# One retention excursion a round, with the state's product in four column groups

## The diff under test

The two calls of `retain` in a round become one, in the place of the second, behind all four masks. The state's product, one full-width matmul for each four heads before, is four matmuls of 32 columns, as the values' products are. One semaphore increment a round stands in place of two.

```diff
-                def retain(m, q):
+                def retain(m):
                     s = m % 2
 
-                    pe.wait_ge(att_ready, m * NR + 2 * q + 2)
-                    heads = range(4 * q, 4 * q + 4)
-                    for k in range(2):
-                        c = q * T + k * P
-                        for r, h in enumerate(heads):
-                            mm(RET_BANK[32 * r:32 * r + 32, c:c + P], Vr[:, 2 * s + k, h, :], Pr1[:, h // 2, k, h % 2],
-                               start=(k == 0), stop=(k == 1), skip_group_check=True)
-
-                    mm(RET_BANK[:, q * T + P:(q + 1) * T], St[:, s, 4 * q:4 * q + 4].rearrange("p h d -> p (h d)"),
-                       Qh[:, s * P:(s + 1) * P], start=False, stop=True, skip_group_check=True).then_inc(ret_ps, 1)
+                    pe.wait_ge(att_ready, (m + 1) * NR)
+                    for q in range(2):
+                        heads = list(enumerate(range(4 * q, 4 * q + 4)))
+                        for k in range(2):
+                            c = q * T + k * P
+                            for r, h in heads:
+                                mm(RET_BANK[32 * r:32 * r + 32, c:c + P], Vr[:, 2 * s + k, h, :], Pr1[:, h // 2, k, h % 2],
+                                   start=(k == 0), stop=(k == 1), skip_group_check=True)
+
+                        for r, h in heads:
+                            last = mm(RET_BANK[32 * r:32 * r + 32, q * T + P:(q + 1) * T], St[:, s, h, :], Qh[:, s * P:(s + 1) * P],
+                                      start=False, stop=True, skip_group_check=True)
+                    last.then_inc(ret_ps, 1)
...
                     fill(h, 0)
                     if h == -1:
                         spread(passes - 1, 1)
-                    if here:
-                        retain(h, 0)
                     if ffn:
                         hidden(h - 2)
                     fill(h, 1)
...
                     fill(h, 2)
                     if here:
-                        retain(h, 1)
+                        retain(h)
                     fill(h, 3)
...
                 def retained(m):
                     s = m % 2
 
-                    act.wait_ge(ret_ps, 2 * m + 2)
+                    act.wait_ge(ret_ps, m + 1)
                     A(Osb[:, 0:2, half(s)], pair_view(RET_BANK), ACT.Copy).then_inc(ret_copied, 1)
```

## The program it belongs to

```python
def _retention(x, Wq, Wk, Wv, Wg, Wo, gn_s, gn_b, Dm, cos, sin):
    Q, K, V = ...                       # x @ W, 8 heads of 16
    Q = _rotate(Q, cos, sin)
    K = _rotate(K, cos, -sin)
    att = jnp.einsum('bnhd,bmhd->bhnm', Q, K) * Dm      # causal, with decay
    Y = jnp.einsum('bhnm,bmhd->bnhd', att, V)
    Y = ...                             # norm of each head
    return jax.nn.swish(x @ Wg) * Y @ Wo
for i in range(4):
    Yr = _retention(_layer_norm(X), ...) + X
    X = jax.nn.gelu(_layer_norm(Yr) @ W1[i]) @ W2[i] + Yr
```

## The kernel as it stood

| quantity | value |
|---|---|
| median of three runs | 491.44 us |
| profiled execution, its own time | 493.58 us |
| its span on the slowest core | 491.8 us (other cores 487.3 to 490.1) |
| mean granted TensorE clock, per core | 0.939 to 0.956 |
| PE busy | 416.6 us, 85%, 3200 instructions |
| DVE / ACT / POOL busy | 294.8 / 220.7 / 162.5 us |
| chain that ended last | PE 65%, DVE 16%, ACT 7%, issue 4%, POOL 4% |

### Profiler output for the unedited kernel

How to read it: one execution, slowest core, us unless ns; L and a number is a source line. 1 busy time by engine, 2 the same in 40 slices (tenths; PEclk the granted TensorE clock), 3 DMA queues, 4 the chain that set the end, 5 groups by cost and what they waited for, 6 DMA issues and landing times.

```text
span 491.8 us, 8505 instructions; the slowest of 8 cores (487.3 to 491.8 us)
## 1 busy us (share of the span) xinstructions
PE 416.6 (85%) x3200; PEld 326.2 (66%) x3200; DVE 294.8 (60%) x874; ACT 220.7 (45%) x419; POOL 162.5 (33%) x197
## 2 busy tenths in 40 slices
PE   2599988977999889789898889888988898889863
PEld 2495655656756556567786678776876786778642
DVE  3335973255259812676676676777777767766622
ACT  3337535441263355243464546444654455546310
POOL 4206753011063220234323533354435234533330
PEclk9799999977999999889998999998998989999956
DMA  7990000000000000000000000000000000000000
GB/s 215 329 328 17 1 1 2 1 2 0 0 1 1 1 1 2 0 1 1 1 1 1 1 1 2 1 1 2 0 1 1 1 3 1 2 2 12 12 11 11
DMA packets 3768, 11.99 MB, mean 24 GB/s; under 512 B 272, under 2 KB 2576, under 8 KB 3472
## 3 DMA queue, kind: packets, MB, share of 16 engines
q1 hardware_dynamic: 3728, 11.45, 7.4%
HBM read 10.92 MB, written 0.52 MB: 23 GB/s over the span
## 4 chain that ended last, share of the span: by engine, by line
PE 65%; DVE 16%; ACT 7%; issue 4%; POOL 4%; DMA 2%; SPq 1%; POOLq 0%; DVEq 0%
PE bank L591 16%; PE bank L902 6%; PE bank L955 4%; PE bank L582 4%; PE bank L584 4%; PE bank L583 3%; PE bank L1006 3%; PE bank L981 3%; PE bank L741 3%; PE bank L958 3%; ACT Pr L1183 3%; DMA s_ffn<-w_ffn 2%; PE bank L578 2%; POOL ln_r_mid L1338 2%; PE bank L762 2%
## 5 line engine op out<-in xcount | busy, mean ns | idle before, releaser
L591 PE MATMUL bank<-s_ffn,hf 128*128 128x128 f32 x544 | 75.8, 285 | 9.7 <-DVE acc L1526 7.4
L591 PEld LDWEIGHTS bank<-s_ffn,hf 128*128 128x128 f32 x544 | 70.3, 199 | 15.9 <-issue 11.4
L1408 POOL TENSOR_TENSOR Km<-Km,s_attn 128x256 f32<-128x256 f32 x32 | 23.1, 742 | 108.8 <-PE bank L981 100.0
L1416 POOL TENSOR_TENSOR rr<-rv,s_start 128x8 f32<-128x8 f32 x32 | 51.7, 1634 | 1.6 <-DVE rv L1756 1.6
L1197 ACT ACTIVATE Km<-bank,s_attn 128x256 f32<-128x256 f32 x32 | 16.7, 562 | 66.3 <-PE bank L578 66.3
L1183 ACT ACTIVATE Pr<-bank 128x384 f32<-128x384 f32 x64 | 28.6, 497 | 37.7 <-PE bank L822 37.7
L1745 DVE TENSOR_TENSOR Pr<-bank,s_attn 128x512 f32<-128x512 f32 x64 | 39.7, 683 | 0.4 <-PE bank L942 0.4
L1084 ACT ACTIVATE hf<-bank 128x512 f32<-128x512 f32 x32 | 18.7, 596 | 46.6 <-PE bank L584 46.5
L1357 POOL TENSOR_TENSOR Kr<-Kg,s_attn 128x512 fp32r<-128x512 f32 x24 | 24.0, 1039 | 40.2 <-DVE Kg L1643 40.2
L1677 DVE TENSOR_REDUCE mx<-bank 128x2 f32<-128x512 f32 (+1 forms) x48 | 31.2, 684 | 2.9 <-PE bank L810 2.7
L1526 DVE SCALAR_TENSOR_TENSOR acc<-bank,comb,acc 128x128 f32<-128x128 f32 x64 | 19.4, 345 | 22.3 <-PE bank L591 22.3
(11 more groups left out here) (164 smaller groups left out, 954.5 us busy)
## 6 DMA issues: line engine op xcount, KB each, us to landing
s_attn<-w_attn SPq DMA_DIRECT2D x1, 3402.0 KB, 20.6
s_ffn<-w_ffn SPq DMA_DIRECT2D x1, 2944.0 KB, 30.7
s_ffn<-w_ffn SPq DMA_DIRECT2D x2, 768.0 KB, 10.0
s_attn<-w_attn SPq DMA_DIRECT2D x1, 583.5 KB, 9.4
s_late<-w_late SPq DMA_DIRECT2D x1, 528.0 KB, 21.6
x_in_xn<-x SPq DMA_DIRECT2D x2, 256.0 KB, 9.7
s_ffn<-w_ffn SPq DMA_DIRECT2D x2, 256.0 KB, 4.7
out<-Kg SPq DMA_DIRECT2D x4, 128.0 KB, 1.8
```

Of the source, the lines that this page charges most:

```text
L591: last = mm(dst[:, col + i * P:col + (i + 1) * P], lhs[j][:, k * P:(k + 1) * P], rhs_blocks[j], start=(j == 0), stop=(j == n - 1))
L1408: last = G.tensor_tensor(dst[:, k], Gs[:, k], row, ALU.mult)
L1416: G.tensor_tensor(rr[:, s, heads], rv[:, s, heads], W["minus_half"][:, 0:H1], ALU.pow).then_inc(var_root, 1)
```

## Expected

PE was taken to bound the rounds. One retention excursion of likely 1.7 us in place of 1.98 us saves 0.28 us a round, 4.5 us in 16, waits little changed: likeliest 487.0 us, range 483.0 to 492.0.

## Measured

Run time went down by 1.0%.

Run beside the kernel before on one chip, the changed kernel took 0.9898 of its time, 95% interval 0.9863 to 0.9933. On the 491.44 us of before that is 486.4 us, 5.0 us less. The ratio leaves out three of the fourteen executions (539.55, 513.60 and 507.25 us), in which the chip was in a slower state. The changed kernel's own median was 487.44 us.

A forecast was written before the change was run, and what follows sets the result against it.

The forecast's parts named there:

- That PE bounds the rounds and the saving reaches the end: In the rounds the chain of waits runs through PE from the transposes to the out-projection, with both retention excursions in it.
- That 0.20 us of the state product's 0.42 us is the turn: In each old excursion, 0.20 of 0.42 us for two state instructions is turning from four column groups to the whole array.
- The new excursion's length: The round's single retention excursion takes 1.5 to 1.9 us, likely 1.7, with one turn out, against 1.98 before.
- 28 or 36 ns for a narrow instruction: Time of one 32-column instruction in retention: 28 ns from 0.11/4 by shape, 36 ns from 0.57/16, entry included.
- forecast of 4.5 us: Saving on PE's retention over 16 rounds, from 0.28 us less a round.
- That waits change little: At retention's new place the fourth mask is done; the third, done at 2.05 us, is near the projection's start, about 2.2.
- the forecast's 2.7 us: Time for a round's four masks, 4 x 0.68 us, against about 4 us of PE work ahead of retention.
- That the middle norm's wait stays: PE's 21.2 us wait for the middle norm begins behind the out-projection, so it neither hides the saving nor adds to it.
- The way to the other side: Earlier hidden product and projection meet copies or third mask, state streams overlap worse: 0.5 us more a round, 499 us; chance of over 1% slower 0.11.

## Afterwards

### Why the prediction was right, and where its terms were off

**The main cause.** The kernel became about 1% faster (ratio 0.9898, and 0.9914 when repeated) because TensorE turns from full-width products into four column groups and back once a round instead of twice. At the full clock a turn costs 0.13 us in (the first 16 narrow instructions take 0.57 us, the next 16 take 0.44) and 0.20 us out (the next full-width load stands idle 0.20 us). That is 0.33 us a round, 5.3 us in 16 rounds. Measured were 5.0 us (the interval is 0.7% to 1.4% of the time) and, when repeated, 4.2 us (0.7% to 1.1%). With two excursions kept and only the state's product made narrow, the ratio was 0.9988 (0.9974 to 1.0002). With everything moved behind the four masks but the array still turning twice, it was 1.0020 (1.0004 to 1.0036). With one excursion and the state's product left full-width behind it, it was 0.9913 (0.9895 to 0.9931), beside 0.9914 for the change on the same chip. The cleanest pair has the state's products full-width and all retention behind the four masks, and differs in the order alone: with two turns a round 494.14 us, with one 489.21 us. So the number of turns makes the difference, not the form of the state's product and not the place.

**That PE bounds the rounds and the saving reaches the end.** Right. Retention stood in the chain of waits before and after, and 5.3 us off PE brought 4.2 to 5.0 us off the kernel. From the first scores to the last out-projection the traces took 246.0 us before and 240.5 us after (mean of the eight cores).

**That 0.20 us of the state product's 0.42 us is the turn.** This was read from two wide instructions taking 0.42 us where others take 0.22. Right: made narrow, the product took 0.22 us, and the full-width work behind it grew by 0.19 to 0.20. The Trainium skill, TensorEngine Tiling (Array Packing), section Key Properties, says that changing the tiling mode drains TensorE. The trace agrees, with 0.20 us of idle weight load at each way out.

**The new excursion's length.** The sum had 1.5 to 1.9 us, likely 1.7, with the way out; the trace shows 1.65. So the saving of a round was 0.33 us and not 0.28. The error was to leave 28 or 36 ns for a narrow instruction open: 0.57/16 has the way in spread over it, and the second sixteen show 27.5 ns, a quarter of a wide instruction's 110. The forecast of 4.5 us was 0.8 us below what the turns took off PE. That its 487.0 us came so close to the measured 486.4 is in part luck: this term was too small, the next one was put at nothing, the clock was not in the sum, and the three nearly cancel.

**That waits change little.** Right for the masks, and too low in sum. The fourth mask was done by the new place, and the third held the projection up only once, for 0.3 us. The four masks were even done sooner than the forecast's 2.7 us, which took four times the mean of one; they overlap, and four take 2.48 us in DVE's timeline of before:

```profile
344.53 2.48 DVE L1745 TENSOR_TENSOR Pr<-bank,s_attn 128x512 f32<-128x512 f32 x4
```

What was not foreseen is that the new place itself costs something: with the retention only moved there, still with two turns a round, the kernel was 0.2% slower, about 1 us. All of PE's waits in the rounds together (mean of the eight cores) were 24.0 us before, 25.7 with the move alone and 25.8 in the changed kernel. The wait for `hf`, the experts' hidden values from DVE, is most of the growth: 2.0 us before, 3.1 with the move alone and 3.3 in the changed kernel. Why `hf` comes later was not separated.

**What the clock gave.** The sum had no term for it. The mean granted clock in the rounds was 0.986 before and 0.996 after, 0.993 when the change was run again. If PE set every step, that would be worth 2.5 and 1.7 us, an estimate from these clocks and the length of the rounds, and an upper bound. It isn't the main cause: with the move alone the clock was 0.991, and the kernel was no faster. One turn a round with full-width states had 0.990, the same waits within 0.1 us, and rounds 5.4 us shorter than the kernel with the move alone.

**That the middle norm's wait stays.** Right: PE waited 21.2 us for it before, 21.8 after, in 15 waits each. The work of DVE and POOL that ends this wait begins behind the out-projection in the chain of waits, so a saving ahead of it shifts it whole.

**The way to the other side.** Slower by 0.5 us a round, from copies, the third mask and poor overlap of the state's narrow streams, did not come: eight of those took 0.22 us, as long as two wide ones without a turn. A real danger was the place. The same single excursion put ahead of the hidden product and the projection made PE wait 15.0 us for the masks, and the kernel 2.3% slower (1.0209 to 1.0253).

### What to carry to other kernels

When narrow and full-width products are mixed, count how often TensorE changes between column groups and the full array before counting how wide the products are. Here every change there and back cost 0.33 us at the full clock, as much as three wide 128-column instructions, and a small wide product between two narrow groups added one such change. Gather the narrow work at one point, behind the last of its inputs and with other ready work ahead of it; when a product in the wrong form seems dear, look at whether the next instruction becomes dear once its form is changed.

### What the runs showed of the hardware

- The way out cost the same before two kinds of work: a float32 hidden product grew from 0.87 to 1.06 us behind narrow work, the first of the experts' split products from 0.24 to 0.43 us.
- Two turns next to each other were not cheaper than two turns apart: a round's retention took 1.98 us in both.
- Four column groups shared the array fully for these 128-column products: 27.5 ns a narrow instruction against 110 ns a wide one. The Trainium skill, TensorE: Matmul & The Clock Gate, section The mechanism, says that matmuls start and end in program order. The trace agrees for the starts: the changed kernel's narrow instructions stand as sixteen, eight, sixteen and eight, as the program issues them. Packed, they still took a quarter each.
